# Another order of small DVE and ACT work in a fused LayerNorm, linear attention and top-2 expert kernel

**Profiler page.** The page is one execution under the profiler, slowest core; times in us unless marked ns, Lnnn a source line. Parts: engine busy times, 40 slices in busy tenths (PEclk is TensorE's granted clock), DMA queues, the critical chain, the costliest instruction groups (busy, mean ns, idle before and its releaser), DMA issues.

```text
span 271.6 us, 7841 instructions
## 1 busy us (share of the span) xinstructions
PE 206.4 (76%) x2765; PEld 182.6 (67%) x2765; DVE 194.3 (72%) x546; ACT 180.6 (67%) x437; POOL 152.2 (56%) x177
## 2 busy tenths in 40 slices
PE   0288259988889999563799999999999999990000
PEld 0246138877667788453599999999999999990000
DVE  2596338585865976763788888888878888870794
ACT  1561553764777635221599999999999999990572
POOL 6464646677767777500076667666676676672000
PEclk9999856999999999886899999999999999996555
DMA  6998111111111114113244333434311111113999
GB/s 169 270 430 262 40 40 42 45 50 52 50 42 50 53 50 119 53 50 70 63 110 111 101 109 101 111 100 110 92 42 41 41 51 41 51 43 102 275 297 283
DMA packets 36015, 28.59 MB, mean 105 GB/s; under 512 B 4864, under 2 KB 33552, under 8 KB 35728
## 3 DMA queue, kind: packets, MB, share of 16 engines
q1 hardware_dynamic: 30192, 18.70, 24.6%
q0 software_dynamic: 4352, 9.05, 9.9%
q10 hardware_dynamic: 1440, 0.40, 0.7%
HBM read 15.91 MB, written 12.23 MB: 104 GB/s over the span
## 4 chain that ended last, share of the span: by engine, by line
PE 24%; POOL 20%; DVE 15%; issue 15%; ACT 12%; DMA 7%; DVEq 2%; SPq 2%; ACTq 1%; POOLq 0%
PE bank L838 21%; POOL y_dram L301 20%; DMA wo_sb<-in_woT 3%; ACT xn L396 3%; ACT bank L484 2%; DMA y_dram<-xT,xg 2%; DVE wsets L665 2%; DMA wraw<-y_dram 2%; ACT xT L490 2%; PE bank L965 2%; PE bank L852 2%; SPq L364 2%; DVE xs L732 2%; DVE xin L831 1%; DVE xin L827 1%
## 5 line engine op out<-in xcount | busy, mean ns | idle before, releaser
L301 POOL DMA_INDIRECT y_dram<-xT,xg x72 | 76.1, 1058 | 55.0 <-ACT xT L496 52.3
L274 POOL DMA_INDIRECT slot_dram<-xs,slot_i x64 | 63.3, 990 | 31.5 <-DVE slot_i L599 14.4
L800 DVE SCALAR_TENSOR_TENSOR xT<-bank,xT 128x512 f16<-128x512 f32 x72 | 49.6, 688 | 8.9 <-ACT xT L490 5.2
L838 PE MATMUL bank<-xs,xT 128*128 128x128 f16 x648 | 48.2, 220 | 0.3
L838 PE MATMUL bank<-xT,xs 128*128 128x128 f16 x648 | 45.0, 219 | 0.3 <-ACT xT L476 0.3
L732 DVE COPY xs<-wsets 128x2184 int16 x54 | 39.2, 727 | 7.3 <-issue 7.3
L490 ACT ACTIVATE xT<-bank 128x512 f16<-128x512 f32 x72 | 43.5, 605 | 0.3 <-PE bank L838 0.3
L838 PEld LDWEIGHTS bank<-xs,xT 128*128 128x128 f16 x648 | 38.5, 98 | 3.5 <-DVE xT L800 2.6
L838 PEld LDWEIGHTS bank<-xT,xs 128*128 128x128 f16 x648 | 37.7, 98 | 0.5 <-ACT xT L476 0.4
L484 ACT ACTIVATE bank<-xs 128x512 f32<-128x512 f32 x54 | 32.9, 609 | 5.0 <-DVE xs L732 4.9
L838 PE MATMUL bank<-xT 128*128 128x128 f16 x432 | 30.2, 219 | 1.3 <-DVE xT L800 1.1
(11 more groups left out here) (152 smaller groups left out, 397.4 us busy)
## 6 DMA issues: line engine op xcount, KB each, us to landing
xg<-slot_dram SPq DMA_DIRECT2D x72, 66.0 KB
wraw<-y_dram SPq DMA_DIRECT2D x16, 256.0 KB, 5.3
wraw<-in_w1T SPq DMA_DIRECT2D x1, 2048.0 KB, 13.0
wraw<-in_w2T SPq DMA_DIRECT2D x1, 2048.0 KB, 14.2
out<-xin SPq DMA_DIRECT2D x8, 256.0 KB, 4.4
xin<-in_x SPq DMA_DIRECT2D x3, 512.0 KB, 8.0
y_dram<-xT,xg POOLq DMA_INDIRECT x72, 2.4
slot_dram<-xs,slot_i POOLq DMA_INDIRECT x64, 2.3
```

What stands on the lines that cost most here:

```text
L274: po.indirect_dma_start(out=slot_dram, out_offset=bass.IndirectOffsetOnAxis(ap=slot_i[:, k, j:j + 1], axis=0), in_=xs[:, j, :], in_offset= ...
L301: po.indirect_dma_start(out=y_dram, out_offset=bass.IndirectOffsetOnAxis(ap=xg[:, t, 2 * C:2 * C + 2].bitcast(I32), axis=0), in_=yb[:, t % ...
L800: ve.scalar_tensor_tensor(hl[:, u % 2, :], hidden_bank[u][:, :], 0.0, hh[:, u % 2, :], ALU.max, ALU.subtract).then_inc(S["hl_ready"], 1)
L838: return pe.matmul(o, l, r, start=start, stop=stop, skip_group_check=True)
```

**Timings so far.**

- median of 3 runs: 273.17 us (271.77 to 274.05)
- the profiled execution: 273.36 us, span 271.6 us
- busy: TensorE, DVE, ACT, GpSimd: 206.4, 194.3, 180.6, 152.2 us
- TensorE busy, 20 to 30 us; 30 to 35 us; 35 to 40 us: 6.99; 2.00; 2.73 us
- granted clock, 30 to 35 us; 35 to 45 us; 50 to 110 us: 0.68; 0.50; 1.00
- TensorE busy, 110 to 120 us; 120 to 130 us: 6.32; 3.44 us
- granted clock, 110 to 120 us; 120 to 130 us: 0.83; 0.70
- last copy to the experts' regions issued by GpSimd: 114.81 us

**Task.**

```python
xn = (x - mean) / sqrt(var + 1e-5)                      # over the 128 channels
# attention, 16 heads of 8
q, k, v = xn @ Wq.T + bq, xn @ Wk.T + bk, xn @ Wv.T + bv
f = lambda t: exp(t / sqrt(8) @ R - 0.5 * sum((t / sqrt(8)) ** 2))   # per head
kv = f(k).T @ v                                         # per head, over 256 tokens
z = 1 / (sum(f(q)) + 1e-8)
attention = (f(q) @ kv * z) @ Wo.T + bo
# experts: 8, each 128 -> 512 -> 128, top 2 by a softmax router
probs = softmax(xn @ router_w.T); top_w, top_idx = top_k(probs, 2)
top_w = top_w / (sum(top_w) + 1e-9)
y = relu(xn @ w1[e].T + b1[e]) @ w2[e].T + b2[e]
experts = sum over the two picks of top_w * y
```

**Change tried.**

- Sync queue: it now loads the small weights too, q, k and v after the first two pieces of x, and the output weight after the third. They came on ACT's queue.
- TensorE: the positions of group 1 and the squared-norm terms of group 0 (`exponents_b`) come before the v projection of group 0.
- ACT: `normed` is in two parts, the norm and the high copy. In the steps the norm follows the eviction of `transposed`, ahead of the features, and the high copy stands behind the square of q. The features of group 0 come before the norm of group 2, and the squares of group 1 after it. The gates' exponentials move behind the loop.
- DVE: the statistics of groups of eight tiles are in two halves, in other places. The low weights come three at a time in steps 3 to 6 (12 in all), two in step 1 and two at the end, where it was two at a time in steps 2 to 6 and six at the end. The tile tables and gate inputs move from the end of step 6 to step 7, between the weighing of group 6 and the key sums. The weighing of group 7 comes before the last low weights and the first expert set.

```diff
@@ sync
-            for i in range(3):
-                rows_of_x(i)
+            rows_of_x(0)
+            rows_of_x(1)
+            for dst, src in ((w3[:, 0, :], wqT), (w3[:, 1, :], wkT), (w3[:, 2, :], wvT)):
+                sp.dma_start(dst, src).then_inc(S["wsmall_in"], 16)
+            rows_of_x(2)
+            sp.dma_start(wo_sb[:, :], woT).then_inc(S["wsmall_in"], 16)
@@ scalar
-            for dst, src in ((w3[:, 0, :], wqT), (w3[:, 1, :], wkT), (w3[:, 2, :], wvT), (wo_sb[:, :], woT)):
-                ac.dma_start(dst, src).then_inc(S["wsmall_in"], 16)
...
             transposed(1)
+            ac.wait_ge(S["bpq_ready"], 1)
+            features(0)
             deviation(2)
             normed(2)
-            ac.wait_ge(S["bpq_ready"], 1)
-
-            for g in range(NG):
+            square(S["q_proj"], 1, q2[:, :], 0, S["q_sq"])
+            square(S["k_proj"], 1, k2[:, :], 1, S["k_sq"])
+            transposed(2)
+            normed(3)
+            deviation(3)
+            ac.wait_ge(S["w1_in"], 16)
+            ac.wait_ge(S["w2_in"], 16)
+            weights_high(0)
+
+            for g in range(1, NG):
                 h = g + 2
-                if 0 < g and h < NG:
+                if h < NG:
                     transposed(h)
+                if h + 1 < NG:
+                    normed_exact(h + 1)
                 features(g)
                 if g < NG - 1:
                     square(S["q_proj"], g + 1, q2[:, :], 0, S["q_sq"])
-                if g >= 1:
-                    attended(g - 1)
+                if h + 1 < NG:
+                    normed_high(h + 1)
+                attended(g - 1)
                 if g < NG - 1:
                     square(S["k_proj"], g + 1, k2[:, :], 1, S["k_sq"])
-                if g == 0:
-                    transposed(h)
-                if h + 1 < NG:
-                    normed(h + 1)
...
                 if g == 2:
                     deviation(4)
-                weights_high(g)
-                if g == NG - 2:
-                    exponentials()
+                if g == 1:
+                    weights_high(1)
+                if g < NG - 1:
+                    weights_high(g + 1)
+            exponentials()
@@ vector, the first groups (all of it was: moments(0) scales(0) moments(1) low_part(0) scales(1) split_weights()
@@ choose(0) place(0) low_part(1) split_folded() split_biases() choose(1) moments(2) place(1) output_bias() scales(2))
+            moments(0)
+            scales(0)
+            moments(1)
+            low_part(0)
+            scales(1)
+            moments(2, b=12)
+            split_weights()
+            choose(0)
+            place(0)
+            low_part(1)
+            split_folded()
+            split_biases()
+            choose(1)
+            place(1)
+            moments(2, a=12)
+            output_bias()
+            values(0)
+            scales(2)
+            moments(3, b=20)
+            low_part(2)
+            key_values(0)
+            moments(3, a=20)
+            choose(2)
+            place(2)
+            low_part(3)
+            scales(3)
+            bias_rows()
@@ vector, a step
+                if g == NG - 1:
+                    tile_tables()
+                    gate_exponents()
+                key_values(g)
...
                 if g == 1:
                     moments(4, b=28)
+                    weights_low(0, 2)
                 if g == 2:
                     moments(4, a=28)
-                    weights_low(0)
                     scales(4)
                 if 3 <= g < NG - 1:
-                    weights_low(g - 2)
+                    weights_low(3 * g - 7, 3 * g - 4)
                 if g == NG - 2:
                     tile_ends()
-                    tile_tables()
-                    gate_exponents()
-
-            for g in range(NG):
+
+            for g in range(1, NG):
                 dve_step(g)
-            for e in range(NG - 3, NG):
-                weights_low(e)
+            weigh(NG - 1)
+            weights_low(2 * NG - 2, 2 * NG)
             ve.wait_ge(S["experts_known"], 1)
             ve.wait_ge(S["b2_in"], 32)
             first_sets()
-            weigh(NG - 1)
             residual(NG - 1)
@@ tensor
             exponents_k(0)
+            positions(1)
+            exponents_b(0)
             project_v(0)
-            exponents_b(0)
-            positions(1)
             project_q(1)
             sums(0)
             project_k(1)
```

More of the change, by code:

```diff
@@ L387, in deviation, with normed_exact @@
                 ac.activation(rs0[:, tiles], lnv[:, tiles], ACT.Exp, scale=-0.5).then_inc(S["rs_ready"], 1)
-            def normed(g):
+            def normed_exact(g):
                 b = g % 2
@@ L397, in normed, with normed_high @@
                 last.then_inc(S["xn_ready"], 1)
+            def normed_high(g):
                 ac.wait_ge(S["xn_ready"], g + 1)
-                ac.activation(xs[:, g * GT:(g + 1) * GT, 0:C], xn[:, b, :, :], ACT.Copy).then_inc(S["hi_ready"], 1)
+                ac.activation(xs[:, g * GT:(g + 1) * GT, 0:C], xn[:, g % 2, :, :], ACT.Copy).then_inc(S["hi_ready"], 1)
+            def normed(g):
+                normed_exact(g)
+                normed_high(g)
             def transposed(g):
@@ L625, in output_bias @@
                 step(ve.tensor_tensor(bo_rows[32:33, :], bo_bc[32:33, :], bo_hi[32:33, :], ALU.subtract))
[L627 to L643, removed]
             def values(g):
@@ L658, in residual, with weights_low @@
                                  xin[:, ds(g * GT, GT), :], ALU.add).then_inc(S["acc_ready"], 1)
[L660 to L665, removed]
+            def weights_low(first, end):
+                for n_ in range(first, end):
+                    e, i = n_ // 2, n_ % 2 * 2
+                    raw = (wraw, wraw2)[n_ % 2]
+                    ve.wait_ge(S["w_hi"], n_ + 1)
+                    hi, lo = (wsets[:, ds(e * WSET + (i + s) * F, F)] for s in range(2))
+                    ve.scalar_tensor_tensor(lo, raw[:, ds(e * F, F)], WS, hi, ALU.mult, ALU.subtract).then_inc(S["w_lo"], 1)
             def key_values(g):
@@ L737, in first_sets @@
                 fetch_set(0, 0, e[1], wait_used=False)
+            ve.wait_ge(S["consts"], at["before"])
+            moments(0)
[25 more added lines that the diff above has]
+            bias_rows()
             def dve_step(g):
@@ L741, in dve_step @@
                 values(g)
[L742 to L746, removed]
+                weigh(g - 1)
                 if h < NG:
@@ L750, in dve_step @@
                     tile_counts()
-                if g:
-                    key_values(g)
+                if g == NG - 1:
+                    tile_tables()
+                    gate_exponents()
+                key_values(g)
                 if h < NG:
@@ L756, in dve_step @@
                     low_part(h + 1)
[L757 to L762, removed]
+                residual(g - 1)
                 if g == 1:
                     moments(4, b=28)
+                    weights_low(0, 2)
                 if g == 2:
                     moments(4, a=28)
-                    weights_low(0)
                     scales(4)
                 if 3 <= g < NG - 1:
-                    weights_low(g - 2)
+                    weights_low(3 * g - 7, 3 * g - 4)
                 if g == NG - 2:
                     tile_ends()
-                    tile_tables()
-                    gate_exponents()
-            for g in range(NG):
+            for g in range(1, NG):
                 dve_step(g)
-            for e in range(NG - 3, NG):
-                weights_low(e)
+            weigh(NG - 1)
+            weights_low(2 * NG - 2, 2 * NG)
             ve.wait_ge(S["experts_known"], 1)
```

**Forecast.** Before the untouched expert stage, one chain across TensorE, DVE and ACT was taken to bound the kernel, so that stage's start counts. 273.2 - 6.8 (end) - 3.0 (front) gives 263.4 us; predicted 263.5, between 258.5 and 268.5.

**After the run.** The kernel now needs 6.2% less time.

The changed kernel takes 256.52 us (254.16 to 257.23, 4 runs) against 273.21 us: the ratio is 0.938, with a 95% interval of 0.930 to 0.945. That is 17.0 us less (14.9 to 19.0), where the forecast was 263.5 us. Times are medians; each "us less" follows from the ratio with its interval, which compares means, and so it can differ from the difference of the medians by up to 1 us (16.7 us here). In the profiled executions the span went from 271.6 to 254.2 us.

The account below looks back on a forecast made before the run.

Parts of the forecast that it names:

- Smaller moves in the loop I count as nothing: In the attention loop: the change's smaller moves there were given no gain, 0 us in the sum.
- strongest way to a slower kernel: Four loop steps each pay 1.65 us norm and 0.6 us third low weight, 9 us; front gains nothing: 275.4 us; slower 0.03.
- The end: End of the attention, on DVE: two waits shortened, 1.8 us and about 5 us, together 6.8 us.
- 1.8 us for the tables and gate inputs: DVE before group 6's weighing: 2.4 us of work moves into idle time, less one low weight of 0.6 us.
- 5 us for the weighing of group 7: DVE after group 6's residual: weighing follows directly, two low weights behind it, instead of waiting until 124.09; about 5 us.
- The front: First groups: features of group 0 go first, part of TensorE's 4.90 us idle returns, transposes of group 2 some 3 us earlier.

**Why the prediction was wrong: right direction, sum too small.**

The forecast was 263.5 us, 9.8 us less; measured were 256.5 us, 17.0 us less. The main cause of the measured outcome is the work at the end of the attention: with the tables, the last weighing and the low weights moved alone, the kernel before took 264.0 instead of 272.6 us, 8.7 us less (7.3 to 10.1), half of the whole. The changes to the first two groups alone gave 5.1 us (3.4 to 6.7), and ACT's norm placed ahead of the features in the loop alone 3.2 us (1.6 to 4.9). Against the forecast's 6.8, 3.0 and 0 us that is 1.9, 2.1 and 3.2 us too little.

**"Smaller moves in the loop I count as nothing" was the step that failed most.** It put this term at nothing and gave no reason. The forecast saw ACT's norm ahead of the features only as a danger of 1.65 us a step. With that one move made alone the kernel took 269.2 instead of 272.6 us. TensorE had waited 3.9 us in four places for the split rows of the next group, ahead of its transposes; the norm ahead of the features lets these rows come earlier, and in step 4 it takes 1.64 us where ACT had stood idle for 1.54 us between the eviction and the features. The prediction's strongest way to a slower kernel, a loop longer by 9 us, was refuted: the loop's stage went from 62.1 to 57.7 us, and the third low weight of a step, on DVE, left no trace in it (61.8 us with the end changed alone).

**The end was forecast as 6.8 us and gave 8.7 us.** The forecast added two waits of DVE: 1.8 us for the tables and gate inputs moved into idle time, and 5 us for the weighing of group 7 moved ahead. With the end changed alone the traces show 1.8 and 4.6 us for them. The missing term is TensorE's clock. After the 3.3 and 6.3 us in which TensorE stood idle ahead of the last two transposes, the granted clock was 0.50, that is 1.2 of 2.4 GHz, and the products behind them took about twice as long: 1.92 us instead of 1.06 us for the key sums, 2.07 instead of 1.16 us for the last projection. Two groups pay 1.3 to 1.6 us each. With products that nobody reads in these gaps, and every wait of DVE left in place, the clock stayed at 1.00 and the kernel gained 2.1 us (1.0 to 3.1). The change shortens the two gaps to 1.5 and 1.4 us, and the clock holds at 1.00 up to the last transpose of the attention. It is not rid of the half clock: behind that transpose the clock is 0.50 from 110 to 114 us in the changed kernel. The Trainium skill, in "TensorE: Matmul & The Clock Gate", section "Part 1: The HAM clock gate", says that half rate is the state at rest and that activity releases it, with only 1.2 and 2.4 GHz as levels. By that rule the trace agrees: 0.50 after the gaps and 1.00 with work in them.

**The 5 us for the weighing of group 7 need the low weights moved too.** With the weighing alone moved ahead the kernel took 3.1 us less (2.0 to 4.3). The 5 us were counted with only two low weights behind it, and that condition matters: with six of them, 3.7 us, the first expert set became the last thing waited for, and TensorE stood 3.3 us ahead of the expert products. The moves at the end work together.

**The front was forecast as 3 us and gave 5.1 us.** That the features' wait goes and a wait behind the norm of group 2 comes was right: 4.90 us became 0.47 and 2.38 us. The size of this step was right too: from the start of that norm to the transposes of group 2 it took 6.7 us with the old front and 3.6 to 4.2 us with the new one, 2.5 to 3.0 us less. A part of it is the clock again, as the key sums of group 0 took 2.07 us at 0.50 behind the 4.90 us of idle time and 1.13 us at 1.00 without it. What the forecast had wrong is that the norm of group 2 would stay where it was. It began 15.1 us after the transposes of group 0 instead of 17.5 us, though other kernels with the old front had it at 15.8 to 17.5 us, so that this term is known only as 0.6 to 2.4 us. How much of it is the new order of the statistics and how much the order on TensorE was not separated. With the small weights back on ACT's queue the changed kernel took 257.4 us, 0.9 us more, which the intervals do not settle.

**What the forecast did not ask for is what would bind next.** The chain of waits of the changed kernel has a new owner; its shares of the span by engine, and then by line:

```profile
POOL 39%; issue 18%; DMA 16%; DVE 9%; PE 9%; ACT 4%; SPq 2%; DVEq 1%; POOLq 1%
POOL y_dram L301 28%; DMA slot_dram<-xs,slot_i 11%; POOL slot_dram L274 9%; PE bank L854 8%; DMA y_dram<-xT,xg 3%; DMA wraw<-y_dram 2%; DVE xin L847 2%; DVE xin L843 2%; ACT xn L397 1%; SPq L368 1%; PE bank L868 1%; ACT xT L410 1%; DVE top_at L594 1%; DVE st L563 1%; DMA xg<-slot_dram 1%
```

In the kernel before, TensorE had 24% and GpSimd 20% of it. Of GpSimd's 39%, 28% are the scatters of results in the expert stage (L301), which had 20% before. New ahead of that stage are the scatters to the experts' regions (L274) with 9%, and the time until they landed with 11%; the list of the kernel before has neither. From 47 to 100 us there is never more than 0.31 us of idle time ahead of one of them in the changed kernel. The last ones, on GpSimd's timeline:

```profile
105.45 0.95 POOL L274 DMA_INDIRECT slot_dram<-xs,slot_i  x1 [0.30 <-issue]
106.71 0.96 POOL L274 DMA_INDIRECT slot_dram<-xs,slot_i  x1 [0.30 <-issue]
```

the same chain in order of time behind them (start, length, what), with the last scatter's landing and the first load of rows:

```profile
106.71 2.30 DMA slot_dram<-xs,slot_i
...
110.16 0.38 SPq L355
...
110.73 1.78 DMA xg<-slot_dram
```

and TensorE's first transposes of expert rows:

```profile
112.07 0.88 PE L1048 MATMUL bank<-id,xg 128*128 128x128 f16 x4 [1.24 <-DMA xg<-slot_dram]
```

The last scatter is issued at 106.7 us and has landed at 109.0 us, the load of the rows is issued at 110.2 us, and TensorE waits 1.24 us for it. In the kernel before, the last scatter was issued at 114.8 us, and TensorE took the first rows at 130.0 us without a wait. The stage at the end took 17.5 us in the changed kernel and 16.1 us with the end changed alone. So about 1.4 us were given back, within the error of the sum of the three parts: the 1.24 us of waiting for GpSimd's scatters, and some 0.25 us of clock, as the four transposes took 0.88 us here and 0.63 us there. That a faster attention would now gain nothing was not tried.

**What to carry to other kernels.**

Where an engine waits for two things in turn, look for independent work that fits into the first wait: the norm of 1.64 us in a gap of 1.5 us moved the rows of the next group ahead and cost the features almost nothing. When waits at the end of a stage are taken away, add what TensorE's clock gives back: look at the granted clock behind each gap and price the products there by rows at full clock. Work moved behind a critical operation must still leave room for the next consumer; the weighing moved alone got 3.1 us, with the low weights out of the way and the tables moved it got 8.7 us.

**What the runs showed of the hardware.**

Keeping TensorE busy with 36 unneeded products of 512 columns made the kernel faster by 2.1 us (1.0 to 3.1). Twelve of them took 2.75 us, 0.23 us each, in 3.3 us of idle time.

A scatter of one tile by GpSimd occupies it for 0.96 us in most cases (1.0 us in the mean) with 0.30 us of issue between two, and lands 2.3 us after its issue. In "DMA: Bandwidth & Descriptors", section "Anatomy of one DMA — SWDGE (gpsimd) path", the Trainium skill gives such a DMA a fixed cost of about 2.0 us, to which the time for the bytes is added. The 2.3 us measured here are in line with it. With two scatters per tile, 64 scatters at 1.27 us are 81 us (an estimate from these rows); in the changed kernel the first was issued at 17.4 us and the last had landed at 109.0 us.

The start of the kernel, up to the first transposes, took from 10.8 to 13.0 us in eight profiled executions. Kernels with the same first instructions differ by it, so a difference of 1 us at an early mark is no effect of the change.
